# Weighted sums in pairs of units, and the denominators on VectorE alone, in a cross-attention kernel

**Profile.** One profiled execution on the slowest core, in us unless ns is written; L12 is line 12 of the kernel. 1 busy time (PEld: TensorE's weight loads), 2 busy tenths in 40 slices (PEclk: granted clock), 3 DMA queues, 4 the chain that ended last, 5 costly groups with the idle time before them and its releaser, 6 DMA issues. The chain is left out here.

```text
span 1378.8 us, 18759 instructions
## 1 busy us (share of the span) xinstructions
PE 1221.4 (89%) x6018; PEld 725.4 (53%) x6018; DVE 1106.7 (80%) x1027; ACT 868.6 (63%) x1126; POOL 824.1 (60%) x410
## 2 busy tenths in 40 slices
PE   6699999999999999999999998577775488888885
PEld 3455555555555555555555542255543366666664
DVE  4478988988888888888898879854954689999997
ACT  3277777777777777777777776124731556666663
POOL 2277677777777787677777776343730444444444
PEclk9899999999999999999999999878876799999999
DMA  6934433433334334434433330518100967677771
GB/s 216 221 82 111 102 94 96 114 91 98 100 91 113 94 82 114 107 72 109 114 80 95 92 92 1 199 34 187 25 0 6 347 233 268 249 250 267 249 249 57
DMA packets 96201, 179.38 MB, mean 130 GB/s; under 512 B 12112, under 2 KB 12640, under 8 KB 96160
## 3 DMA queue, kind: packets, MB, share of 16 engines
q1 hardware_dynamic: 94192, 173.29, 43.5%
q0 software_dynamic: 1968, 5.58, 1.8%
HBM read 97.04 MB, written 2.10 MB: 72 GB/s over the span
## 5 line engine op out<-in xcount | busy, mean ns | idle before, releaser
L533 DVE TENSOR_TENSOR den_acc<-den_acc,probs 128x1536 f32<-128x1536 f32 x256 | 601.0, 2348 | 87.6 <-ACT probs L402 77.2
L402 ACT ACTIVATE probs<-psum 128x1024 f32<-128x1024 f32 x512 | 523.4, 1026 | 211.4 <-PE psum L309 196.8
L257 POOL TENSOR_TENSOR den_acc<-den_acc,probs 128x512 f32<-128x512 f32 x256 | 494.6, 1932 | 229.3 <-ACT probs L402 223.3
L309 PE MATMUL psum<-wide,k_stack 128*128 128x512 f32 x1024 | 347.3, 421 | 14.8 <-DMA wide<-qh 10.8
L309 PEld LDWEIGHTS psum<-wide,k_stack 128*128 128x128 f32 x1024 | 171.9, 188 | 256.9 <-issue 201.2
L364 PE MATMUL psum<-probs,v 128*32 128x512 f32 x2048 | 272.7, 605 | 1.0 <-ACT probs L402 1.0
L1523 POOL TENSOR_TENSOR wsplit_l<-w,wsplit_h 128x2048 fp32r<-128x2048 f32 x26 | 133.1, 5120 | 141.7 <-ACT wsplit_h L1721 141.6
L1721 ACT CAST wsplit_h<-w 128x2048 fp32r<-128x2048 f32 x68 | 129.2, 1916 | 59.7 <-PE psum L1570 59.7
L169 POOL TENSOR_TENSOR ctx_l<-ctx_raw,ctx_h 128x512 fp32r<-128x512 f32 x48 | 103.9, 2168 | 19.7 <-ACT ctx_h L406 19.7
L1646 DVE TENSOR_TENSOR wsplit_l<-w,wsplit_h 128x2048 fp32r<-128x2048 f32 x42 | 103.3, 2460 | 1.4 <-ACT wsplit_h L1721 1.3
L364 PEld LDWEIGHTS psum<-probs,v 128*32 128x32 f32 x2048 | 40.3, 108 | 92.5 <-issue 90.6
(11 more groups left out here) (213 smaller groups left out, 1621.1 us busy)
## 6 DMA issues: line engine op xcount, KB each, us to landing
w<-in_w SPq DMA_DIRECT2D x68, 1024.0 KB, 7.0
k_stack<-k_split SPq DMA_DIRECT2D x512, 128.0 KB, 2.7
ctx_raw<-in_ctxT SPq DMA_DIRECT2D x16, 768.0 KB, 4.7
b<-in_b POOLq DMA_DIRECT2D x9, 256.0 KB, 3.5
wide<-qh SPq DMA_DIRECT2D x8, 256.0 KB, 7.3
q_stack_s<-qh_s SPq DMA_DIRECT2D x8, 256.0 KB, 5.3
q_stack_s<-ql_s SPq DMA_DIRECT2D x8, 256.0 KB, 5.7
k_stack_s<-khl_s POOLq DMA_DIRECT2D x8, 256.0 KB, 11.1
```

The costliest lines, as they stand in the source:

```text
L257: pool.tensor_tensor(dacc[:, g, ND:, :], dacc[:, g, ND:, :], pr[i % 2][:, ND:, :], ALU.add).then_inc(den_pool, 1)
L309: last = pe.matmul(sbank(j), ks[:, g, j, c * P:c * P + P], qs[:, j, g, :], start=True, stop=True)
L402: act.activation(pr[i % 2][:, 2 * pair:2 * pair + 2, :], ps[:, pair * 1024:pair * 1024 + 1024], ACT.Exp).then_inc((ea_done, eb_done)[pair], 1)
L533: dve.tensor_tensor(dacc[:, g, 0:ND, :], dacc[:, g, 0:ND, :], pr[i % 2][:, 0:ND, :], ALU.add).then_inc(den_dve, 1)
```

**Starting point.**

- time, median of 3 runs: 1379.11 us (1377.77 to 1381.63)
- span of the profiled execution: 1378.8 us
- PE busy in the stretch 300 to 600 us: 300.00 us
- DVE, ACT and POOL busy there: 256.07, 225.90 and 220.45 us
- adds into the denominators on DVE (L533), 256: 2348 ns each
- adds into the denominators on POOL (L257), 256: 1932 ns each
- exponentials of a pair (L402), 512: 1026 ns each
- context remainder on POOL (L169), 48: 2168 ns each
- mean of granted TensorE clock from 300 to 600 us: 1.00

**Task.**

```
q = layernorm(x) @ Wq + bq        # 512 x 512
k = ctx @ Wk + bk                 # ctx is 8192 x 384
v = ctx @ Wv + bv
attn = softmax(q k^T / sqrt(32))  # per head
x = x + (attn v) @ Wo + bo
...
```

**Change tried.** PE now handles two units at a time: scores and context products of both, then the weighted sums of both. There are four probability buffers instead of two; the fourth lies where the queries were kept, whose store it waits for. DVE adds all four heads and makes the context remainders of all but the first two blocks, and POOL has no work left in the loop. The raw context lies in the place of its low part, and the split keys share a middle row. On DVE the add of a unit now comes ahead of the keeping of a group's output and of the keys' low part, and on ACT the other copies come behind the second exponential of their unit and not between the two.

```diff
-            craw = sb(outer, "ctx_raw", [P, NK, KB])
-            khl = [sb(ctx, f"k_split{i}", [P, 2, KB], F32R) for i in range(2)]
+            khl = sb(ctx, "k_split", [P, 3, KB], F32R)
+            craw = [nc.alloc_sbuf_tensor_at(f"ctx_raw{i}", [P, NK, KB], F32, offset=cl_at + i * 4 * NK * KB)
+                    for i in range(2)]
-            pr = [sb(ctx, f"probs{i}", [P, HG, T]) for i in range(2)]
-            ND = 3
+            pr = [sb(ctx, f"probs{i}", [P, HG, T]) for i in range(3)]
+            pr.append(nc.alloc_sbuf_tensor_at("probs3", [P, HG, T], F32, offset=s.x1_at))
...
# GpSimd
-                                pool.tensor_tensor(dacc[:, g, ND:, :], dacc[:, g, ND:, :], pr[i % 2][:, ND:, :],
-                                                   ALU.add).then_inc(den_pool, 1)
-                                if i in (6, 10, 14) and not last:
-                                    ctx_low(pool, b + 2, par, i // 4 - 1)
...
# TensorE
+                    def weighted(b, par, i):
+                        g, c = i // CB, i % CB
+                        for j in range(HG):
+                            hd = (g * HG + j) * D
+                            last_mm = pe.matmul(ps[D * j:D * j + D, (4 + g % 2) * 512:(5 + g % 2) * 512],
+                                                vb[par][:, c, hd:hd + D], pr[c][:, j, :],
+                                                start=(c == 0), stop=(c == CB - 1), tile_position=(0, D * j))
+                        last_mm.then_inc(pv_done, 1)
...
-                            for i in range(U):
+                            for i in range(0, U, 2):
...
+                                scores(b, i + 1, 0)
                                 if not end:
-                                    kind = "v" if c < 2 else "k"
-                                    lo, hi = ((0, 5), (5, 9))[c % 2]
-                                    product(b + 1, 1 - par, kind, g, lo, hi)
+                                    product(b + 1, 1 - par, kind, g, 0, 2)
+                                scores(b, i + 1, 1)
+                                if not end:
+                                    product(b + 1, 1 - par, kind, g, 2, 5)
+                                if not final:
+                                    scores(*following, 0)
+                                if not end:
+                                    product(b + 1, 1 - par, kind, g, 5, 9)
+                                if not final:
+                                    scores(*following, 1)
...
+                                weighted(b, par, i)
+                                weighted(b, par, i + 1)
...
# ScalarE
                             if pair == 0:
-                                act.wait_ge(pv_done, n - 1)
-                                act.wait_ge(den_dve, n)
-                            else:
-                                act.wait_ge(den_pool, n)
+                                act.wait_ge(pv_done, n - 3)
+                                act.wait_ge(den_dve, n - 2)
...
+                                if first and par == 0 and i == 3:
+
+                                    act.wait_ge(wq_in_q_out, 32)
...
# VectorE
+                                dve.wait_ge(eb_done, n + 1)
+                                dve.wait_ge(den_dve, n + 1)
+                                dve.tensor_tensor(dacc[:, g, :, :], dacc[:, g, :, :], pr[c][:, :, :],
+                                                  ALU.add).then_inc(den_dve, 1)
...
-                                dve.wait_ge(eb_done, n + 1)
-                                dve.wait_ge(den_dve, n + 1)
-                                dve.tensor_tensor(dacc[:, g, 0:ND, :], dacc[:, g, 0:ND, :], pr[i % 2][:, 0:ND, :],
-                                                  ALU.add).then_inc(den_dve, 1)
+                                if i in (7, 11, 13) and not last:
+                                    ctx_low(dve, b + 2, par, (7, 11, 13).index(i))
```

More of the change, by code:

```diff
@@ L128, in cross_attention @@
             ks = sb(ctx, "k_stack", [P, G, HG, KB], F32R)
-            khl = [sb(ctx, f"k_split{i}", [P, 2, KB], F32R) for i in range(2)]
+            khl = sb(ctx, "k_split", [P, 3, KB], F32R)
+            vb_at = next_place(nc)
             vb = [sb(ctx, f"v{i}", [P, CB, C]) for i in range(2)]
             ch = [sb(ctx, f"ctx_h{i}", [P, NK, KB], F32R) for i in range(2)]
+            cl_at = next_place(nc)
             cl = [sb(ctx, f"ctx_l{i}", [P, NK, KB], F32R) for i in range(2)]
+            craw = [nc.alloc_sbuf_tensor_at(f"ctx_raw{i}", [P, NK, KB], F32, offset=cl_at + i * 4 * NK * KB)
+                    for i in range(2)]
             pr_at = next_place(nc)
-            pr = [sb(ctx, f"probs{i}", [P, HG, T]) for i in range(2)]
-            ND = 3
+            pr = [sb(ctx, f"probs{i}", [P, HG, T]) for i in range(3)]
+            pr.append(nc.alloc_sbuf_tensor_at("probs3", [P, HG, T], F32, offset=s.x1_at))
             names = ("ctx_loaded", "ch_done", "cl_done", "v_made", "k_made", "v_kept", "kh_kept", "kl_kept",
-                     "sa_ready", "sb_ready", "ea_done", "eb_done", "pv_done", "o_kept", "den_dve", "den_pool")
+                     "sa_ready", "sb_ready", "ea_done", "eb_done", "pv_done", "o_kept", "den_dve")
             (ctx_loaded, ch_done, cl_done, v_made, k_made, v_kept, kh_kept, kl_kept,
-             sa_ready, sb_ready, ea_done, eb_done, pv_done, o_kept, den_dve, den_pool) = \
+             sa_ready, sb_ready, ea_done, eb_done, pv_done, o_kept, den_dve) = \
                 [sem(ctx, n) for n in names]
@@ L158, in cross_attention, with split_of @@
             qh, ql = [at(n, [P, G, T], pr_at + i * size, F32R) for i, n in enumerate(("qh", "ql"))]
+            k01 = at("k_split01", [P, 2 * HG // 2, KB], pr_at + 2 * size, F32R)
+            k2 = at("k_split2", [P, 2, KB], vb_at + 4 * CB * C, F32R)
             SD = 16 * 2 * HG
+            def split_of(b, g):
+                if isinstance(b, int) and b == 0 and g < 3:
+                    return (k01[:, 0:2, :], k01[:, 2:4, :], k2)[g], 0
+                return khl[:, g % 2:g % 2 + 2, :], g % 2
             def sbank(j):
@@ L164, in cross_attention, with ctx_low @@
             with nc.Block() as block:
[L166 to L170, removed]
+                def ctx_low(eng, b, par, k):
+                    eng.wait_ge(ch_done, b * NK + k + 1)
+                    eng.tensor_tensor(cl[par][:, k, :], craw[par][:, k, :], ch[par][:, k, :].bitcast(F32),
+                                      ALU.subtract).then_inc(cl_done, 1)
                 def stack_q(eng, g, halves, done):
@@ L188, in stack @@
                         sp.wait_ge(kl_kept, b * G + g + 1)
+                        split = split_of(b, g)[0]
                         for j in range(HG):
@@ L191, in stack, with load @@
                                 sp.dma_start(ks[64 * half:64 * half + 64, g, j, :].bitcast(F32),
-                                             khl[g % 2][D * j:D * j + D, :, :].bitcast(F32)).then_inc(k_stacked[g], 16)
-                    def load(b):
-                        sp.wait_ge(cl_done, b * NK)
+                                             split[D * j:D * j + D, :, :].bitcast(F32)).then_inc(k_stacked[g], 16)
+                    def load(b, par):
+                        sp.wait_ge(k_made, b * G - G)
+                        sp.wait_ge(v_made, b * CB - CB)
                         src = ctxT[:, :, bass.ds(b * KB, KB)]
-                        sp.dma_start(craw[:, :, :], src).then_inc(ctx_loaded, 16)
+                        sp.dma_start(craw[par][:, :, :], src).then_inc(ctx_loaded, 16)
                     rows = "(k p) n -> p k n"
-                    sp.dma_start(craw[:, :, :], ctxT[:, :, 0:KB]).then_inc(ctx0_in, 16)
+                    sp.dma_start(craw[0][:, :, :], ctxT[:, :, 0:KB]).then_inc(ctx0_in, 16)
                     sp.dma_start(wv_raw, d["Wv"].rearrange(rows, p=P)).then_inc(wv_in, 16)
@@ L207, in _ @@
                     sp.dma_start(wq, d["Wq"].rearrange(rows, p=P)).then_inc(wq_in_q_out, 16)
-                    load(1)
+                    sp.dma_start(craw[1][:, :, :], ctxT[:, :, KB:2 * KB]).then_inc(ctx_loaded, 16)
                     stack(0, 0)
@@ L221, in blocks @@
                             b = it * 2 + par
+                            if not last:
+                                load(b + 2, par)
                             if not (first and par == 0):
                                 stack(b, G - 1)
-                            if not last:
-                                load(b + 2)
                             if not (last and par == 1):
@@ L240, in _ @@
                     pool.memset(s.ones[:, :], 1.0)
-                    pool.memset(dacc[:, :, ND:, :], 0.0).then_inc(den_pool, 1)
                     for k in range(NK):
@@ L246, in _ @@
                     stack_q(pool, 2, (1,), q_stacked_pool)
-                    def blocks(it, last=False):
-                        for par in range(2):
```

(67 more changed lines are left out.)

**Estimate beforehand.** The prediction took TensorE to bound the loop over context blocks. From 1379 us it subtracted 33 us for fewer trips and added 2 us for the stored queries, giving 1348 us, range 1334 to 1364 us.

**Outcome.** Change in run time: -3.0%.

The kernel after takes 1337.29 us (median of 4 runs, 1335.50 to 1340.16), the one before 1378.44 us beside it. The ratio is 0.9704, with a 95% interval of 0.9681 to 0.9727: 3.0% faster, about 41 us. The profiled execution of after took 1340.16 us, and its span is 1338.5 us.

What follows compares the result with a forecast made beforehand.

Steps and rivals of the forecast that it cites:

- TensorE sets the pace of the loop: Loop over context blocks: TensorE sets the pace, other engines' waits end on it; two units take 6.29 us.
- the trip is what is saved: TensorE's change between full-width and 32-column products, made once for two units instead of twice, saves 0.20 to 0.34 us.
- The size of it: Saving over 120 pairs in 15 blocks with context products: 24 to 41 us, taken as 33.
- The last block was left out of the sum: The saving was counted only over 120 pairs in 15 blocks with context products; no term for the last block.
- VectorE has room, narrowly, for GpSimd's adds and context remainders: VectorE's work in a block: about 45 us, with adds of about 2.33 us, against some 48 us of TensorE.
- The wait for the stored queries before the fourth unit: Before the fourth unit, waiting for the stored queries may cost 2 us once.
- The way to slower: VectorE's adds, not stretched by GpSimd, grow to 3.13 us; about 58 us a block, kernel near 1500 us; slower: 0.08.

**Why the prediction was right.**

The main cause of the 41 us is that TensorE changes between full-width products (scores, context) and 32-column products (weighted sums) half as often, and that each such trip there and back costs 0.32 us. Two units took 6.29 us before and 5.97 us after, and 120 pairs in the 15 blocks with context products make 38.7 us.

- **That TensorE sets the pace of the loop: right.** It is busy for 300.00 of 300 us in the kernel after, and changes elsewhere don't shorten the loop. With TensorE's order alone put back, and the four buffers and VectorE's adds kept, the kernel took 1374.6 us, and with only the handover of GpSimd's adds to VectorE it took 1375.6 us. The 15 blocks took 760.5 and 760.9 us, against 759.7 before and 721.0 after.
- **That the trip is what is saved: right, and shown three ways.** One wide product moved between the two weighted sums of each pair brought 1374.0 us. Four weighted sums in a row brought 1315.5 us, with half of the remaining trips taken away. Full-width weighted sums, which leave out the probabilities of three heads in four and make no trip, brought 1295.2 us and two units of 5.64 us. From 16 trips in a block to none, the 15 blocks fell from 759.7 to 680.8 us: 78.9 us for 240 trips, 0.33 us each. The Trainium skill, TensorEngine Tiling (Array Packing), section Key Properties, says that a change of tiling mode drains TensorE; the traces agree that the change costs time, and give the price here; a draining is not seen by itself in them.
- **The size of it: a little small.** The forecast took 33 us from a span of 24 to 41 us, because it wasn't known whether the second weighted sum would take 0.99 us again or follow the first without a gap. For that the forecast had 0.85 us, which no row of before shows. The two took 1.85 us, so the second added 0.86 to 0.87 us to the 0.99 us of the first. The pair saved 0.32 us, near the upper end of 0.20 to 0.34, and not 0.275, the middle that was taken. The difference, 38.7 - 33 = 5.7 us, is about half of the 11 us between 1348 and 1337.
- **The last block was left out of the sum.** It and the finish behind it became 2.6 us shorter. There, exponentials wait for VectorE's adds (11.2 us in all before); the change of adds alone, without pairs, took 3.3 us off the same stretch.
- **That VectorE has room, narrowly, for GpSimd's adds and context remainders: right.** The add over 2048 columns took 2.29 us. The forecast had 2.33 us by width (1.76 us in plain proportion to width would be 2.35). VectorE was busy for 269 of 300 us.
- **The wait for the stored queries before the fourth unit, which the forecast put at 2 us without a row for it: 0.75 us.** ScalarE waited 2.28 us, and most of it didn't reach TensorE.
- **The way to slower didn't come about.** It was that VectorE's adds, 2.35 us in the mean before against 1.76 us unstretched, aren't stretched by GpSimd and grow to 3.13 us; the kernel would have ended near 1500 us. The stretch was GpSimd's doing. With GpSimd still, all adds took 2.29 us. With GpSimd adding a head again, three heads took 2.16 us instead of 1.76 us, and a context remainder 1.77 us instead of 0.69 us. The Trainium skill, GPSIMD Engine Reference, section Specifications, says that GpSimd shares its way into SBUF with VectorE and contends with instructions that have two inputs there; these numbers agree.

Of the parts of the change, then, one makes the gain, one makes it possible, and one is free. Pairs from only two buffers took 1447.7 us, since ScalarE stood still until a buffer was free: more than two buffers are a condition (three weren't tried). Pairs with GpSimd adding a head took 1336.0 us, the same as without: the handover to VectorE isn't needed for pairs. It pays one step further: with four units at once, GpSimd's help cost 9.5 us (1325.0 against 1315.5), since TensorE then waited for VectorE.

What stays open is the small differences of the price: 0.39 us for each trip taken away between two and four units at once, 0.29 us for the one put back into a pair. Open too is what makes up the price inside TensorE. It lies in three places: 0.11 us in the scores behind the weighted sums, 0.09 us in those ahead of them, and 0.13 us in the sums themselves. A pair of scores between context products takes 0.57 us as well when it had to wait (71.31 to 71.88 us in the trace of after). So the 0.11 us has the size that a pair loses when its weight load doesn't start ahead of it. For the other two no run shows a cause apart from the change of width.

**What to carry to other kernels.**

When TensorE never waits, look at the distances between the starts of its instructions, and compare the same instruction in different neighbourhoods: a pair of scores that took 0.46 us between its like took 0.55 to 0.58 us beside products of another width. Work of one width is worth collecting, as far as buffers let the engine that fills them run on, and until the next engine sets the pace. Before a second engine is given a share of a busy one's work, measure the busy one with the helper still: a quarter of the adds given to GpSimd left VectorE's adds as long as all four.

**What the runs showed of the hardware.**

- A single full-width product between two 32-column groups took 0.43 us from start to start, against 0.23 us between its like, and it also made the second group 0.12 to 0.13 us longer (0.99 us, where it takes 0.86 to 0.87 right behind the first).
- Weight loads didn't run ahead over the change of width in these traces: before the first scores behind weighted sums PEld sat idle for up to 0.8 us, and the load starts with the scores themselves. In the trace of after, 300 to 600 us:

```profile
PEld psum L335 <- issue: 48.5, 153, 0.4
PEld psum L301 <- issue: 41.9, 50, 0.8
```

- An add of two SBUF operands over 1536 columns beside a busy GpSimd took 2.35 us in the mean where VectorE had no slack, longer than 2048 columns alone (2.29 us).
